# Attention heads of a graph network layer: low parts and the value shift on VectorE in place of GpSimd

## The edit

The loop of GpSimd over the heads is dropped. VectorE gets its nine subtractions per head (eight low parts and the value shift), with a tenth for the adjacency in the first five heads, spread between its own instructions. Two of its own are moved: the high part of `phi_q` now comes before the split of `kvT`, and `key_bias` before the second `sum_squares`. GpSimd keeps its work ahead of the loop.

```diff
--- before.py
+++ after.py
@@ -997,11 +997,11 @@
         sp.dma_start(g.bv_row[:], inp["L1_mix_bv"][bass.ds(h, 1)]).then_inc(g.head_w_in[m], 16)
 
 
-def shift_head_values(pool_eng, nc, g, h):
-
-    pool_eng.wait_ge(g.head_w_in[WV], h * 48 + 48)
+def shift_head_values(eng, ops, g, h):
+
+    eng.wait_ge(g.head_w_in[WV], h * 48 + 48)
     raw = g.head_raw[WV]
-    nc.gpsimd.tensor_tensor(raw[:], raw[:], g.wv_first[:].unsqueeze(1).to_broadcast(list(raw.shape)), ALU.subtract).then_inc(g.wv_shifted, 1)
+    ops.tensor_tensor(raw[:], raw[:], g.wv_first[:].unsqueeze(1).to_broadcast(list(raw.shape)), ALU.subtract).then_inc(g.wv_shifted, 1)
 
 
 def bias_head_values(act, nc, g, h):
@@ -1152,7 +1152,7 @@
                 for t in range(T):
                     at = slice(t * R, (t + 1) * R)
                     nc.gpsimd.tensor_tensor(g.edges[:, t, at], g.edges[:, t, at], g.ident[0:R, 0:R], ALU.add)
-                shift_head_values(pool_eng, nc, g, 0)
+                shift_head_values(pool_eng, nc.gpsimd, g, 0)
                 for m in (WV, WO, WK, WQ):
                     pool_eng.wait_ge(g.head_w_hi[m], 1)
                     rest(nc.gpsimd, head_wgt[m], g.head_raw[m]).then_inc(g.head_w_lo[m], 1)
@@ -1574,41 +1574,6 @@
             for part in range(2):
                 nc.gpsimd.memset(kvo[part][:, :, D + 1:ROW].bitcast(F32), 0.0).then_inc(consts, 1)
 
-            def shift_values(h):
-
-                shift_head_values(pool_eng, nc, g, h)
-
-            def weights_low(h, m):
-                pool_eng.wait_ge(w_hi[m], h + 1)
-                rest(nc.gpsimd, wgt[m], raw[m]).then_inc(w_lo[m], 1)
-
-            def qk_low(h, what, f):
-
-                pool_eng.wait_ge(fm_free, h * 6 + (2 * what + f + 1))
-                parts, whole = ((kT_parts, kT), (qT_parts, qT))[what]
-                rest(nc.gpsimd, parts, whole, (slice(None), f)).then_inc(qk_lo, 1)
-
-            def next_head(h, with_adjacency=False):
-                weights_low(h, WK)
-                weights_low(h, WQ)
-                shift_values(h)
-                if with_adjacency:
-                    pool_eng.wait_ge(adj_hi, h)
-                    rest(nc.gpsimd, g.adj, g.edges, (slice(None), bass.ds(h - 1, 1))).then_inc(adj_lo, 1)
-                qk_low(h, 0, 0)
-                qk_low(h, 0, 1)
-                weights_low(h, WV)
-                weights_low(h, WO)
-                qk_low(h, 1, 0)
-                qk_low(h, 1, 1)
-
-            with pool_eng.Fori(0, T) as h:
-                next_head(h + 1, with_adjacency=True)
-            with pool_eng.Fori(T, H - 1) as h:
-                next_head(h + 1)
-            weights_low(H, WK)
-            weights_low(H, WQ)
-
         @block.vector
         def _(dve):
             own = Own(dve, vec)
@@ -1651,6 +1616,21 @@
             first_qk_low(1, 1)
             sum_squares(0, 1)
 
+            def weights_low(h, m):
+                dve.wait_ge(w_hi[m], h + 1)
+                rest(nc.vector, wgt[m], raw[m]).then_inc(w_lo[m], 1)
+
+            def low_part(h, what, f):
+
+                dve.wait_ge(fm_free, h * 6 + (2 * what + f + 1))
+                parts, whole = ((kT_parts, kT), (qT_parts, qT))[what]
+                rest(nc.vector, parts, whole, (slice(None), f)).then_inc(qk_lo, 1)
+
+            def adjacency_low(t):
+
+                dve.wait_ge(adj_hi, t + 1)
+                rest(nc.vector, g.adj, g.edges, (slice(None), bass.ds(t, 1))).then_inc(adj_lo, 1)
+
             def adjacency(t):
 
                 dve.wait_ge(dinv_in, 16)
@@ -1662,15 +1642,21 @@
                 nc.vector.tensor_tensor(halves(g.xT_parts[1][:, f]), fm[f][:, :, 0:CH], halves(g.xT_parts[0][:, f].bitcast(F32)), ALU.subtract)
 
             def head(h, last=False, with_adjacency=False):
+                weights_low(h + 1, WK)
                 dve.wait_ge(uk_exp, h + 1)
                 nc.vector.tensor_single_scalar(phi_k[0][:], exp_k[:], EPS, ALU.add).then_inc(pk_ready, 1)
                 dve.wait_ge(pk_ready, h * 2 + 1)
                 nc.vector.scalar_tensor_tensor(phi_k[1][:], exp_k[:], EPS, phi_k[0][:].bitcast(F32), ALU.add, ALU.subtract).then_inc(pk_ready, 1)
+                if not last:
+                    shift_head_values(dve, nc.vector, g, h + 1)
+                weights_low(h + 1, WQ)
                 if with_adjacency:
                     adjacency(h)
                 dve.wait_ge(px_hi, h + 1)
                 nc.vector.tensor_tensor(pxT[1][:].rearrange("p k m -> p (k m)"), rt[0][:],
                                         pxT[0][:].rearrange("p k m -> p (k m)").bitcast(F32), ALU.subtract).then_inc(px_lo, 1)
+                if with_adjacency:
+                    adjacency_low(h)
 
                 dve.wait_ge(aux_done, h * 2 + 2)
                 z = aux[:, Z0:Z0 + 2 * KB].rearrange("p (k a) -> p k a", k=KB)[:, :, 0]
@@ -1682,21 +1668,25 @@
                     own.settle()
                     rest(nc.vector, g.xn_parts, feature0, (slice(None), slice(None), slice(0, 1))).then_inc(restored, 1)
 
+                dve.wait_ge(fm_free, h * 6 + (UQ + 2))
+                nc.vector.tensor_single_scalar(phi_q[0][:], exp_q[:], EPS, ALU.add).then_inc(pq_ready, 1)
                 dve.wait_ge(kvt_done, h + 1)
                 whole = rt[1][:].rearrange("p (k m) -> p k m", k=KB)
                 nc.vector.tensor_copy(kvT[0][:], whole).then_inc(kvt_hi, 1)
                 dve.wait_ge(kvt_hi, h + 1)
                 rest(nc.vector, kvT, whole).then_inc(kvt_lo, 1)
-                dve.wait_ge(fm_free, h * 6 + (UQ + 2))
-                nc.vector.tensor_single_scalar(phi_q[0][:], exp_q[:], EPS, ALU.add).then_inc(pq_ready, 1)
                 dve.wait_ge(pq_ready, h * 2 + 1)
                 nc.vector.scalar_tensor_tensor(phi_q[1][:], exp_q[:], EPS, phi_q[0][:].bitcast(F32), ALU.add, ALU.subtract).then_inc(pq_ready, 1)
+                if not last:
+                    weights_low(h + 1, WV)
+                    low_part(h + 1, 0, 0)
                 dve.wait_ge(kvo_done, h + 1)
                 nc.vector.tensor_copy(kvo[0][:, :, 0:D], rt[2][:].rearrange("p (k m) -> p k m", k=KB)).then_inc(kvo_hi, 1)
                 dve.wait_ge(kvo_hi, h + 1)
                 nc.vector.tensor_tensor(kvo[1][:, :, 0:D], rt[2][:].rearrange("p (k m) -> p k m", k=KB),
                                         kvo[0][:, :, 0:D].bitcast(F32), ALU.subtract).then_inc(kvo_lo, 1)
                 if not last:
+                    low_part(h + 1, 0, 1)
                     sum_squares(h + 1, 0)
                 else:
                     for f in (1, 0):
@@ -1709,8 +1699,11 @@
                     dve.wait_ge(out_free, h * T + (t + 1))
                     nc.vector.scalar_tensor_tensor(g.att[:, t], bank[0:R, 0:D], rec[:, t:t + 1], g.att[:, t], ALU.mult, ALU.add).then_inc(out_free, 1)
                 if not last:
+                    weights_low(h + 1, WO)
+                    low_part(h + 1, 1, 0)
+                    key_bias(h + 1)
                     sum_squares(h + 1, 1)
-                    key_bias(h + 1)
+                    low_part(h + 1, 1, 1)
 
             with dve.Fori(0, T) as h:
                 head(h, with_adjacency=True)
```

## The program it belongs to

```python
q = (jnp.einsum('bsd,dhk->bshk', inputs, Wq) + bq) * scale
k = (jnp.einsum('bsd,dhk->bshk', inputs, Wk) + bk) * scale
v = jnp.einsum('bsd,dhk->bshk', inputs, Wv) + bv
phi_q = _phi(q, proj)      # exp(u - sq) / sqrt(M) + EPS, u = x @ proj.T, sq = |x|^2 / 2
phi_k = _phi(k, proj)
kv = jnp.einsum('bshm,bshk->bhmk', phi_k, v)
z = jnp.einsum('bshm,bhm->bsh', phi_q, phi_k.sum(axis=1))
attn = jnp.einsum('bshm,bhmk->bshk', phi_q, kv) / z[..., None]
attn_out = jnp.einsum('bshk,hkd->bsd', attn, Wo) + bo
```

## The kernel as it stood

| | before |
| --- | --- |
| times of 3 runs | 700.38, 703.11, 700.38 us (median 700.38) |
| profiled execution, its own time | 702.51 us |
| its span in the profile | 700.7 us |
| TensorE matmul busy | 666.2 us (95%) |
| VectorE busy | 468.8 us (67%) |
| ScalarE busy | 381.1 us (54%) |
| GpSimd busy | 227.9 us (33%) |
| granted TensorE clock, mean of the execution | 0.98 |

### One profiled run, no edit

How to read it: one execution, slowest core, us unless ns; L and a number is a source line. 1 busy time by engine, 2 the same in 40 slices (tenths; PEclk the granted TensorE clock), 3 DMA queues, 4 the chain that set the end, 5 groups by cost and what they waited for, 6 DMA issues and landing times. The chain is left out here.

```text
span 700.7 us, 13004 instructions
## 1 busy us (share of the span) xinstructions
PE 666.2 (95%) x4778; PEld 643.4 (92%) x4778; DVE 468.8 (67%) x972; ACT 381.1 (54%) x651; POOL 227.9 (33%) x220
## 2 busy tenths in 40 slices
PE   8999999599879999889999999999999999999996
PEld 8999999599779999789999999999998889989996
DVE  7999999999456654686566466465555543648763
ACT  7967775774435566475565566465413142365451
POOL 1013030012143336325466565553502024134420
PEclk9999999799888999999999999999999999999998
DMA  4000002000163110021110210211006300022201
GB/s 132 26 1 1 1 2 72 0 2 1 35 192 90 60 48 1 0 85 45 38 52 22 61 37 30 67 38 45 1 1 172 114 9 0 2 87 80 61 0 37
DMA packets 32268, 30.67 MB, mean 44 GB/s; under 512 B 5057, under 2 KB 30328, under 8 KB 32227
## 3 DMA queue, kind: packets, MB, share of 16 engines
q1 hardware_dynamic: 32227, 30.13, 14.4%
HBM read 29.47 MB, written 0.65 MB: 43 GB/s over the span
## 5 line engine op out<-in xcount | busy, mean ns | idle before, releaser
L783 PE MATMUL g_fm<-count_src_space,count_dst_space 125*125 125x313 bf16 x640 | 108.0, 297 | 0.4 <-DVE count_src_space L480 0.3
L110 DVE TENSOR_TENSOR ffn_hid_lo<-ffn_hid,ffn_hid_hi 128x628 fp32r<-128x628 f32 x56 | 51.6, 926 | 54.1 <-ACT ffn_hid L1332 54.0
L783 PEld LDWEIGHTS g_fm<-count_src_space,count_dst_space 125*125 125x125 bf16 x640 | 86.0, 136 | 1.6 <-DVE count_src_space L480 0.6
L477 DVE TENSOR_SCALAR count_dst_space<-count_node_no,count_dst_f 125x626 bf16<-125x626 f16 x160 | 54.3, 376 | 0.1
L1332 ACT ACTIVATE ffn_hid_hi<-g_fm,g_affine 128x628 fp32r<-128x628 f32 x32 | 28.0, 875 | 38.1 <-PE g_fm L1403 33.2
L783 PE MATMUL g_rt<-count_src_space,count_dst_space 125*125 125x313 bf16 x160 | 47.6, 297 | 0.0
L110 POOL TENSOR_TENSOR ffn_w_lo<-ffn_raw,ffn_w_hi 128x512 fp32r<-128x512 f32 x19 | 25.7, 1355 | 46.9 <-DVE ffn_w_hi L1173 46.9
L661 ACT ACTIVATE count_src_space<-count_away,count_field,count_neg_field 125x314 bf16<-125x314 f16 x70 | 39.2, 638 | 0.0
L110 POOL TENSOR_TENSOR heads_kT_lo<-heads_kT,heads_kT_hi 128x628 fp32r<-128x628 f32 x14 | 21.6, 1545 | 51.1 <-ACT heads_kT L1737 51.1
L110 POOL TENSOR_TENSOR g_w_lo<-first_head_raw,g_w_hi 128x512 fp32r<-128x512 f32 x18 | 25.3, 1408 | 30.8 <-ACT g_w_hi L1729 28.6
L110 POOL TENSOR_TENSOR g_w_lo<-first_w,g_w_hi 128x512 fp32r<-128x512 f32 x15 | 22.2, 1477 | 38.4 <-DVE g_w_hi L1173 38.4
(11 more groups left out here) (461 smaller groups left out, 1997.8 us busy)
## 6 DMA issues: line engine op xcount, KB each, us to landing
first_w<-in_L_ffn_expert_w SPq DMA_DIRECT2D x9, 256.0 KB, 4.0
ffn_raw<-in_L_ffn_expert_w SPq DMA_DIRECT2D x9, 256.0 KB, 3.0
first_w<-in_L_ffn_W SPq DMA_DIRECT2D x8, 256.0 KB, 3.7
ffn_raw<-in_L_ffn_W SPq DMA_DIRECT2D x8, 256.0 KB, 3.4
first_head_raw<-in_L_mix_Wk SPq DMA_DIRECT2D x8, 256.0 KB, 2.7
first_head_raw<-in_L_mix_Wq SPq DMA_DIRECT2D x8, 256.0 KB, 2.8
first_head_raw<-in_L_mix_Wv SPq DMA_DIRECT2D x8, 256.0 KB
first_head_raw<-in_L_mix_Wo SPq DMA_DIRECT2D x8, 256.0 KB, 3.3
```

Source lines behind the costliest of these rows:

```text
L110: return engine.tensor_tensor(lo[at], whole[at], hi[at].bitcast(F32), ALU.subtract)
L477: ins = nc.vector.tensor_scalar(hot_dst[:, i, :], node_no[:], dst_f[:, c:c + 1], None, ALU.is_equal)
L783: mm = nc.tensor.matmul(cnt[t][0:R, 0:LO], hot_dst[:, i, t * R:(t + 1) * R], hot_src[:, i, 0:LO], start=first, stop=last)
```

## A guess before measuring

TensorE was taken to bound the head loop; 0.2 us less wait at the output tile against up to 0.05 us delay gave net 0.15 us per head, 1 us over seven heads: 699.4 us, between 697.0 and 704.5.

## Measured

Run time went down by 0.59%.

| kernel | median of its runs | lowest to highest | ratio to before, 95% interval |
| --- | --- | --- | --- |
| before, beside it | 700.84 us (16 runs) | 699.42 to 703.11 | |
| after | 696.97 us (16 runs) | 694.03 to 700.20 | 0.9941 [0.9926, 0.9956] |

The change makes the kernel 0.59% faster, about 4 us where 1 us was forecast. The span of the profiled execution is 695.2 us. Its page gives the busy time, share of the span and number of instructions of each engine as follows.

The account below looks back on a forecast made before the run.

Parts of the forecast that it names:

- What bounds the loop: Head loop: TensorE bounds it, busy 26.86 us of one head's 27.00 us at the full clock.
- that GpSimd's work costs nothing: Head loop: GpSimd's 13.62 us of work per head lies off the path, so its removal alone frees nothing.
- That the low parts fit into VectorE's waits: Head loop: the other low parts go into VectorE's waits; VectorE comes to about 21 of 27 us.
- a slowdown because VectorE comes late: Split of kvo and key features: VectorE late by 0.3 us each, 5 us in all, 705 us; chance 0.20.
- The term for the output tiles: First output tile: added about 0.25 us earlier as the key-square sum shortens; TensorE's 0.35 us wait shrinks by 0.2 us.
- a delay at the split of kvo: Split of kvo: the first key part, ending just before it, delays it by up to 0.05 us.

## Afterwards

### Why the prediction was wrong

**What bounds the loop: right; that GpSimd's work costs nothing: wrong.** The prediction said that TensorE bounds the head loop, that GpSimd's own work is off the path, and that its removal alone therefore frees nothing. TensorE does bound it: a head went to 26.73 us, and the weight loads are now busy 26.97 us of 27.00. The conclusion about GpSimd was the first wrong step: its instructions held back two of VectorE's in each head that TensorE follows closely, and without them a head is 0.54 to 0.59 us shorter. The prediction quoted TensorE's matmuls, busy 26.86 us of a stretch of 27.00, which looks like 0.14 us of room; the weight loads were busy only 26.50 us in it, which leaves 0.50 us, near what was gained.

**That the low parts fit into VectorE's waits: right.** The prediction put the other low parts into the time in which VectorE waits, at no cost, and gave a chance of 0.20 to a slowdown because VectorE comes late. VectorE's busy time in a stretch of 27 us rose from 15.69 to 20.47 us (about 21 had been forecast) and no wait of TensorE grew. The risk that it comes late at the split of kvo or at the key features didn't come true.

**The term for the output tiles: right mechanism, half its size.** The prediction said that the sum of key squares, 2.06 us beside GpSimd's low part of the keys, falls to 0.80 us, that with a key part put in front of it the first output tile still comes 0.25 us earlier, and that TensorE's wait of 0.35 us for it is cut by 0.2 us, less 0.05 us for a delay at the split of kvo. The sum did fall to 0.81 us. From the start of TensorE's output products to VectorE's first reciprocal it was 464.45 - 462.67 = 1.78 us before and is 459.74 - 458.51 = 1.23 us after, 0.55 us earlier, and the wait is gone whole: 0.38 us per head in the position of TensorE's instructions. Three things made the forecast small. The prediction's own figures, the end of the sum at 464.2 instead of 464.52, give 0.32 us and not 0.25. The first key part, at 456.06 to 456.87, didn't delay the split of kvo: it starts 0.43 us behind the start of the last matmuls of its product in both kernels (460.70 and 461.13 before, 456.53 and 456.96 after), which is 0.05 us more. And VectorE's durations were added up: in the kernel after, four instructions in a row of 0.69, 0.80, 0.81 and 0.16 us start at 457.68, 458.29, 459.01 and 459.74, that is 0.61, 0.72 and 0.73 us apart, so the first two, which stand ahead of the sum, each add 0.08 us less than their durations. 0.32, 0.05 and 0.16 us make the 0.53 us that is read between the low part of kvo and the first reciprocal (2.59 us before, 2.06 us after).

**The missing term: a second VectorE instruction held by GpSimd.** The prediction dealt with one overlap of the two engines and put the others at nothing without looking for them. The high part of `phi_k` took 1.17 us before, beside GpSimd's low part of a weight, and takes 0.83 us after. Before, the low part that follows it ended at 449.34, and TensorE's pass over it started at 449.40, 0.67 us behind the pass ahead of it, where the same two passes lie 0.59 us apart after (444.70 and 445.29). The pass behind it followed after 0.69 us before and after 0.60 us now. Together this is 0.16 us per head.

**The sum.** The prediction allowed 0.15 us per head and 1 us in all; it was 0.57 us on average and 4 us: 0.38 us at the output tile and 0.16 us at `phi_k` make 0.54 us in the head where both were read, and the seven heads lie between 0.54 and 0.59 us.

**The main cause of the measured gain** is that GpSimd's subtractions held back VectorE's instructions on SBUF operands at two joints of each head where TensorE has no slack, the first output tile (0.38 us per head) and the low part of `phi_k` (0.16 us). Three measurements bear it. With a single useless GpSimd subtraction per head added to the kernel after, VectorE's low part of the keys went from 0.80 to 1.55 us, a head from 26.73 to 27.36 us, and the time from 697 to 700.30 us (ratio to before 0.9999 [0.9975, 1.0024]). With only the two key parts moved and GpSimd kept away from the sum of key squares, that sum fell from 2.05 to 0.80 us, a head took 26.87 us and the kernel 696.86 us (ratio 0.9957 [0.9934, 0.9980]). The reordering that came with the change isn't the cause: alone it measured 0.9987 [0.9969, 1.0006], and the change without it measured 0.9944 [0.9924, 0.9964]. The part of `phi_k` rests on less: no run frees that joint alone. It follows from the 0.14 us per head that are missing when only the first joint is freed and the high part of `phi_k` stays at 1.17 us.

That a subtraction is shorter on VectorE (0.80 us) than on GpSimd (1.54 us) played no part that the traces show: counted from the start of a head, TensorE's passes over the low parts of keys, queries and weights lose or gain at most 0.04 us between the two kernels, apart from the two joints.

### What to carry to other kernels

When the median duration of a VectorE instruction is well above that of its first occurrence or of another one of the same shape (2054 against 812 ns here), look in the timeline for a GpSimd instruction that started just ahead of it; if an engine that never rests waits behind it, moving or delaying that GpSimd work is worth the time of the wait in every round of the loop. GpSimd can keep most of its work if that is held by a semaphore until the critical instruction of VectorE is made: with two of nine subtractions moved and the next ones held, three quarters of the gain per head were there (0.43 of 0.57 us). Judge the room on TensorE by the weight-load column beside the matmul column, and add up a chain of VectorE instructions by the distances of their starts.

### What the runs showed of the hardware beyond that

- The wait is a matter of who starts first, in both directions. In the kernel before, GpSimd's low part of the second query block started at 470.98, 0.03 us behind a VectorE subtraction of 0.81 us, and took 2.18 us where the same instruction takes 1.54 us undisturbed; VectorE's stayed at 0.81 us. With the two reordered VectorE instructions alone, the same pair met the other way round: GpSimd's started at 469.19 and took 1.53 us, VectorE's subtraction started 0.15 us behind it and took 2.07 us. That cost no time, as TensorE doesn't follow it closely. The Trainium skill, SBUF — State Buffer, section "Who interferes with whom", says that the order of issue and not the shape decides who blocks; these rows agree:

```profile
469.19 1.53 POOL L110 TENSOR_TENSOR heads_qT_lo<-heads_qT,heads_qT_hi 128x628 fp32r<-128x628 f32 x1 [2.56 <-ACT heads_qT L1737]
...
469.34 2.07 DVE L110 TENSOR_TENSOR heads_q_sum_lo<-heads_q_sum,heads_q_sum_hi 128x628 fp32r<-128x628 f32 x1
```

- VectorE instructions with one input in PSUM weren't held: before, the high part of kvo started at 461.13 inside GpSimd's subtraction (460.30 to 461.86) and took its usual 0.69 us, and the additions of output tiles to `att` took 0.48 us beside GpSimd's subtractions (464.64 to 466.91) as they do without them.
- GpSimd's subtraction of a tile from itself took 1.04 us, against 1.29 us for one of the same shape with two different inputs. The first was seen in one of the programs here only, and why it is shorter was not tried.
